# Moving the load and the product of one bias row in the opening of a two-layer graph network with an LSTM stage and attention

## The chip, the cores and the metric

The kernel runs on one core of a Trainium2 chip. The metric is the time of one execution on the device in microseconds (us), as the median of several runs. The engines are TensorE (PE, with its weight loads shown apart as PEld), VectorE (DVE), ScalarE (ACT), GpSimd (POOL) and SyncE (SP); SPq and ACTq are the instructions with which SP and ACT issue transfers.

## The reference

For 64 batches of 128 steps by 128 features (float32), with one adjacency matrix for all:

```
h = relu(adj @ (x @ Wg0 + bg0))
h = relu(adj @ (h @ Wg1 + bg1))
for p in 1..4:                       # windows of p steps
    last = lstm_last(Wih[p-1], Whh[p-1], ..., windows of h)
    h[:, last step of each window] = last
x = layernorm(x + h)
x = layernorm(x + attention(x, W, adj))   # 4 heads, masked where adj == 0
```

The part that matters here is the first line: the kernel computes adj @ x first, then multiplies with Wg0, and adds adj @ (bg0 in every row), which is a 128x128 matrix that is the same for every batch.

## The kernel before, in words

The work has three stages: the graph network with the first LSTM pass, the LSTM windows of 2 to 4 steps, and the attention. The change is in the first microseconds of the first stage.

The 64 batches are taken in 16 groups of four. `graph_schedule` runs one body for each group number g on every engine, the first eight written out, then a loop, then four more; each body works on several groups at once, one step of the pipeline each. On TensorE the body (`graph_body`, lines 701 to 710) is: `adj_x(g)` (adjacency times x, line 631), `times_wg1(g-2)` (lines 620 to 622), `turn_weights(g)` (transposes of one quad of LSTM weights, line 698, and for g = 1 of the summed LSTM biases, line 693), `adj_h(g-1)` (line 641), `times_wg0(g)` (line 654), `turn_biases(g)` (line 685), `pass1_gates(g-3)` (lines 620 to 622 again). `turn_biases` does something only for g = 0 and g = 1: it waits until the bias rows have landed and multiplies them with the transposed adjacency, into a bank of its own (bank 4 for g = 0).

Each engine works through its own list in order. The path of group 0 is: x lands (semaphore `x_in`), TensorE makes adj @ x, ScalarE copies it out (`copy_ax`, line 977), TensorE multiplies with Wg0 (`times_wg0`), VectorE copies the bias product to `bias0` (`keep_biases`, line 1208) and adds it (`add0`, line 1219), ScalarE applies relu (`relu0`, line 984), and TensorE makes adj @ h (`adj_h`, line 641). In `graph_body` of VectorE `keep_biases(g)` stands ahead of `add0(g)`. The transposed adjacency itself is made before all this (lines 614 and 1200).

`keep_busy(n)` (line 606) issues n transposes of the identity into a bank that is not read; seven stand before the adjacency's transpose, six behind it, and four in `times_wg0(0)`, ahead of the wait for Wg0 (line 649). All matmuls here are float32; each of 128x128 stands in the trace as two instructions, each transpose as one.

Transfers: SP issues the adjacency, x of group 0, the rows of bg0 (line 418), x of group 1, the first LSTM weights (line 423), the rows of bg1 (line 426), six shifted pieces of the adjacency (lines 429 and 430) and then x and weights of the later groups; x of group g waits until adj @ x of group g - 2 is done (line 414). ScalarE's list begins with four transfers (lines 965 to 968: Wg0, Wg1 and the two LSTM biases, which VectorE adds in line 1202), then the copy of the identity (line 970), ahead of which a table load stands in the trace. The rows of bg0 and bg1 are read with `partition_broadcast`: 512 bytes of memory go to each of 128 partitions.

Of the kernel before, what the change touches and what calls it, by code (L numbers as in the profile page):

```python
# [30 lines left out]
P = 128  # L31
# [90 lines left out]
def reach(engine, semaphore, count):  # L122

    if not isinstance(count, int) or count > 0:
        engine.wait_ge(semaphore, count)


def build(nc, x, adj, Wg0, bg0, Wg1, bg1, Wih, Whh, bih, bhh, Wqkv, out):
# [3 lines left out]
    with ExitStack() as ctx:  # L132
        def sem(name):
            return ctx.enter_context(nc.semaphore(name))

        def sb(stack, name, shape, dtype=F32):
            return stack.enter_context(nc.sbuf_tensor(name, shape, dtype))
# [61 lines left out]
        bg0_rows = sb(gcn_mem, "bg0_rows", [P, DIM])  # L199
# [60 lines left out]
        adj_in, shifted_in, wg0_in, wg1_in, bg0_in, bg1_in = (sem(s) for s in ("adj_in", "shifted_in", "wg0_in", "wg1_in", "bg0_in", "bg1_in"))  # L260
# [89 lines left out]
        def last_group(g):  # L350

            return isinstance(g, int) and g == GROUPS - 1
# [16 lines left out]
        def attention_schedule(body):  # L369
            for g in range(GROUPS + 2):  # L370
                body(g, g % 2)
# [10 lines left out]
        def normalised_by_scalar(g):  # L382

            return GROUPS - 3 <= g < LAST
# [16 lines left out]
        def exists(g):  # L401

            return not isinstance(g, int) or 0 <= g < GROUPS
# [4 lines left out]
        @block.sync  # L408
        def _(sp):
            sp.dma_start(adj_nat[:], adj).then_inc(adj_in, 16)  # L410

            def load_x(g, q):

                reach(sp, ax_mm, g - 1)
                sp.dma_start(xr[q][:], x_groups[g]).then_inc(x_in[q], 16)

            load_x(0, 0)
            sp.dma_start(bg0_rows[:], bg0.partition_broadcast(P)).then_inc(bg0_in, 16)
            load_x(1, 1)

            def load_weights(n):
                source, p = (Wih, n) if n < MAX_SKIP else (Whh, n - MAX_SKIP + 1)
                sp.dma_start(w_raw[:, n], source[p].rearrange("(q r) k -> r q k", r=P)).then_inc(w_in[n], 16)

            load_weights(0)
            sp.dma_start(bg1_rows[:], bg1.partition_broadcast(P)).then_inc(bg1_in, 16)
            for h in range(1, HEADS):
                shift = h * HEAD_DIM
                sp.dma_start(adj_shifted[shift:P, h - 1, :], adj[0:P - shift]).then_inc(shifted_in, 16)
                sp.dma_start(adj_shifted[0:shift, h - 1, :], adj[P - shift:P]).then_inc(shifted_in, 16)  # L430
            for g in range(2, GROUPS):
                load_x(g, g % 2)
                if g <= QUADS:
                    load_weights(g - 1)
                if g == QUADS + 1:
                    sp.dma_start(wqkv[:], Wqkv).then_inc(qkv_weights_in, 16)

            def load_again(g):
                if not exists(g):
                    return  # L440
                if g < 2:
                    sp.wait_ge(ax_mm, GROUPS)
                reach(sp, y_done, g - 1)
                sp.dma_start(xr[g % 2][:], x_groups[g]).then_inc(x_in[g % 2], 16)

            def store(g, q):
                if not exists(g):
                    return
                if normalised_by_scalar(g):
                    sp.wait_ge(scalar_res, g - (GROUPS - 3) + 1)  # L450
                else:
                    sp.wait_ge(res_done, g + 1)
                sp.dma_start(out_groups[g], res[q][:]).then_inc(stored[q], 16)

            for g in range(FIRST + 1):
                load_again(g)

            def body(g, q):
                load_again(g + FIRST + 1)

                if g - 3 < LAST - 1:
                    store(g - 3, (q + 1) % 2)

            attention_schedule(body)
            for i, half in enumerate(HALVES):
                sp.wait_ge(last_done, 1 + i)
                sp.dma_start(out_groups[LAST][:, half, :], res_last[:, half, :]).then_inc(last_stored, 16)
            sp.wait_ge(stored[0], 16 * (GROUPS // 2 - 1))
            sp.wait_ge(scalar_stored, 16)
            sp.wait_ge(stored[1], 16 * (GROUPS // 2 - 1))  # L470
            sp.wait_ge(last_stored, 16 * 2)
# [133 lines left out]
        def _(pe):  # L605
            def keep_busy(n):

                for _ in range(n):
                    pe.transpose(bank[:, W_BANK, 0:P], ident[:], ident[:])
# [14 lines left out]
            def adj_x(g, q):  # L624

                if not exists(g):
                    return
                pe.wait_ge(x_in[q], g * 8 + (16 - 8 * q))
                reach(pe, ax_copied, g)
                for b in range(GB):  # L630
                    mm = pe.matmul(bank[:, AX_BANK, b * P:(b + 1) * P], xr[q][:, b, :], adjT[:], start=True, stop=True)  # L631
                mm.then_inc(ax_mm, 1)

            def adj_h(g, q):

                if not exists(g):
                    return
                pe.wait_ge(h0_done, g + 1)
                reach(pe, ah_lo_done, g)
                for b in range(GB):  # L640
                    mm = pe.matmul(bank[:, AH_BANK, b * P:(b + 1) * P], h0[q][:, b, :], adjT[:], start=True, stop=True)  # L641
                mm.then_inc(ah_mm, 1)

            def times_wg0(g, q):

                if not exists(g):
                    return
                if isinstance(g, int) and g == 0:
                    keep_busy(4)
                    pe.wait_ge(wg0_in, 16)  # L650
                pe.wait_ge(ax_copied, g + 1)
                reach(pe, pre0_done, g)
                for b in range(GB):
                    mm = pe.matmul(bank[:, XW_BANK, b * P:(b + 1) * P], ax[q][:, b * P:(b + 1) * P], wg0[:], start=True, stop=True)  # L654
                mm.then_inc(xw_mm, 1)

            def times_wg1(g, q):

                if not exists(g):
                    return  # L660
                if isinstance(g, int) and g == 0:
                    pe.wait_ge(wg1_lo_done, 1)
                pe.wait_ge(ah_lo_done, g + 1)
                reach(pe, pre1_done, g)
                product(bank[:, HW_BANK, :], wg1_hi[:], wg1_lo[:], ah_hi[q][:], ah_lo[q][:], True, True).then_inc(hw_mm, 1)
# [12 lines left out]

            def turn_biases(g):

                if not isinstance(g, int) or g > 1:
                    return
                pe.wait_ge((bg0_in, bg1_in)[g], 16)
                left, right = ((adjT, bg0_rows), (bg1_rows, adjT))[g]
                pe.matmul(bank[:, BIAS_BANK[g], 0:P], left[:], right[:], start=True, stop=True).then_inc(prep_pe, 1)

            def turn_weights(g):
                n = weight_quad(g)
                if n is None:
                    return  # L690
                if n == 0:
                    pe.wait_ge(bias_sum, 1)
                    pe.transpose(bank[:, LSTM_BIAS_BANK, 0:4 * MAX_SKIP], b_sum[:],
                                 ident[0:4 * MAX_SKIP, 0:4 * MAX_SKIP]).then_inc(bias_mm, 1)
                pe.wait_ge(w_in[n], 16)
                reach(pe, w_lo_done, n)
                for k in QUARTERS:
                    mm = pe.transpose(bank[:, W_BANK, k * P:(k + 1) * P], w_raw[:, n, k, :], ident[:])
                mm.then_inc(wT_mm, 1)

            def graph_body(g, q):
                r = (q + 1) % 2
                adj_x(g, q)
                times_wg1(g - 2, q)
                turn_weights(g)
                adj_h(g - 1, r)
                times_wg0(g, q)
                turn_biases(g)
                if not last_group(g - 3):
                    pass1_gates(g - 3, r)  # L710

            graph_schedule(pe, graph_body)


# [248 lines left out]
        @block.scalar  # L963
        def _(act):
            act.dma_start(wg0[:], Wg0).then_inc(wg0_in, 16)
            act.dma_start(wg1[:], Wg1).then_inc(wg1_in, 16)
            act.dma_start(b_raw[:, 0, :], bih.rearrange("p (q r) -> (p q) r", r=P)).then_inc(lstm_biases_in, 16)
            act.dma_start(b_raw[:, 1, :], bhh.rearrange("p (q r) -> (p q) r", r=P)).then_inc(lstm_biases_in, 16)
# [603 lines left out]
```

## Time and profile before

| | |
|---|---|
| median of 3 runs | 472.36 us (471.91 to 472.67) |
| time of the profiled execution | 472.41 us |
| its span, first to last instruction | 470.5 us |
| mean granted clock of TensorE | 0.995 |
| PE busy | 450.2 us, 96% of the span, 3477 instructions |
| DVE busy | 363.9 us, 77% |
| ACT busy | 363.3 us, 77% |
| POOL busy | 229.7 us, 49% |

The profiled execution took 1.9 us more than its span. Busy shares are averages over the three stages. In the timeline a row gives start, duration, engine, line, operation and what is written and read; in brackets stands how long the engine was idle before and what released it. Matmuls are pipelined: the records of neighbouring ones overlap, so the distance between two starts tells the pace. A row of merged instructions (x8) runs from the first start to the last end.

### The profile page before, as it was taken

The numbers are of one execution on the slowest core, as the hardware profiler recorded it, in microseconds if no ns is written. First come the engines' busy times: TensorE is split into PE (matmuls) and PEld (weight loads), VectorE is DVE, ScalarE is ACT, GpSimd is POOL, SyncE is SP. The second block draws the span as 40 slices with busy tenths as digits, with TensorE's granted clock in tenths as the row PEclk, the third lists the DMA queues.
The fourth block names the chain that finished last, engine by engine and source line by source line (L and its number), as shares of the span: only waits on it lengthen the run. The fifth ranks groups of instructions, "written<-read, shape, count | busy, mean of one in ns | idle before, by whom it ended". The sixth has DMA issues, their size and how long they took to land.

```text
span 470.5 us, 9898 instructions
## 1 busy us (share of the span) xinstructions
PE 450.2 (96%) x3477; PEld 369.4 (78%) x3477; DVE 363.9 (77%) x771; ACT 363.3 (77%) x976; POOL 229.7 (49%) x258
## 2 busy tenths in 40 slices
PE   8999999999999999999999999997999999999972
PEld 7899899867777899999888878775777777777751
DVE  1787778887777777777665567757899999999776
ACT  3688888886676766666666756668999999999995
POOL 1033333455454534433332213332379999999855
PEclk9999999999999999999999999999999999999998
DMA  6322111100000000000000001000103113111003
GB/s 182 110 89 64 46 50 40 45 1 0 1 2 0 0 2 0 1 0 2 0 1 0 0 13 34 24 22 5 43 4 89 49 46 92 48 47 46 24 26 89
DMA packets 30508, 15.73 MB, mean 33 GB/s; under 512 B 1120, under 2 KB 30464, under 8 KB 30464
## 3 DMA queue, kind: packets, MB, share of 16 engines
q1 hardware_dynamic: 29584, 14.75, 11.1%
q8 instruction: 26, 0.43, 0.4%
q10 hardware_dynamic: 880, 0.41, 0.3%
q14 instruction: 18, 0.15, 0.1%
HBM read 10.96 MB, written 4.19 MB: 32 GB/s over the span
## 4 chain that ended last, share of the span: by engine, by line
PE 72%; ACT 14%; DVE 8%; issue 5%; POOL 0%; ACTq 0%; POOLq 0%; DVEq 0%
PE bank L620 17%; PE bank L621 17%; PE bank L622 17%; ACT probs L1106 10%; PE bank L833 4%; PE bank L654 3%; PE bank L631 3%; PE bank L641 3%; DVE neg_max L1324 2%; PE bank L762 2%; PE bank L847 1%; PE bank L822 1%; PE bank L891 1%; PE bank L773 1%; DVE x_rest L1370 1%
## 5 line engine op out<-in xcount | busy, mean ns | idle before, releaser
L1050 ACT ACTIVATE gate<-bank,gate_bias 128x512 f32<-128x512 f32 (+1 forms) x182 | 112.6, 665 | 22.2 <-PE bank L622 21.2
L1106 ACT ACTIVATE probs<-bank,neg_max 128x128 f32<-128x128 f32 x240 | 84.5, 404 | 4.9 <-DVE neg_max L1324 4.9
L512 POOL TENSOR_TENSOR cell<-gate,cell 128x512 f32<-128x512 f32 (+1 forms) x32 | 43.1, 1347 | 80.3 <-ACT gate L1050 80.1
L620 PE MATMUL bank<-state_hi,wih_lo 128*128 128x512 f32 (+1 forms) x182 | 71.6, 393 | 1.5 <-ACT gate L1005 0.9
L622 PE MATMUL bank<-state_hi,wih_hi 128*128 128x512 f32 (+1 forms) x182 | 70.9, 390 | 0.0
L621 PE MATMUL bank<-state_lo,wih_hi 128*128 128x512 f32 (+1 forms) x182 | 70.9, 390 | 0.0
L1059 ACT ACTIVATE cell_tanh<-cell 128x512 f32<-128x512 f32 (+1 forms) x50 | 30.6, 613 | 49.7 <-DVE cell L1302 45.0
L1106 ACT ACTIVATION_READ_ACCUMULATOR probs<-bank,neg_max 128x1 f32 x240 | 58.5, 244 | 0.0
L620 PE MATMUL bank<-hid_hi,whh_lo 128*128 128x512 f32 (+1 forms) x128 | 49.7, 389 | 0.0
L621 PE MATMUL bank<-hid_lo,whh_hi 128*128 128x512 f32 (+1 forms) x128 | 49.0, 383 | 0.0
L622 PE MATMUL bank<-hid_hi,whh_hi 128*128 128x512 f32 (+1 forms) x128 | 48.9, 382 | 0.0
L1324 DVE TENSOR_REDUCE neg_max<-bank 128x4 f32<-128x512 f32 x64 | 43.1, 677 | 6.4 <-PE bank L833 6.4
L491 POOL CAST state_hi<-state 128x512 fp32r<-128x512 f32 (+1 forms) x16 | 13.7, 856 | 60.3 <-DVE state L1260 60.3
L1310 DVE TENSOR_TENSOR hid<-gate,cell_tanh 128x512 f32<-128x512 f32 (+1 forms) x32 | 26.2, 818 | 21.0 <-ACT cell_tanh L1059 21.0
L620 PEld LDWEIGHTS bank<-state_hi,wih_lo 128*128 128x128 f32 x182 | 34.2, 188 | 9.7 <-ACT gate L1005 1.8
L564 POOL TENSOR_SCALAR res<-z,mv,rstd 128x128 f32<-128x128 f32 x52 | 41.3, 805 | 0.0
L621 PEld LDWEIGHTS bank<-state_lo,wih_hi 128*128 128x128 f32 x182 | 34.2, 188 | 6.9 <-issue 0.2
L622 PEld LDWEIGHTS bank<-state_hi,wih_hi 128*128 128x128 f32 x182 | 34.2, 188 | 6.9
L1005 ACT ACTIVATE gate<-bank,gate_bias 128x512 f32<-128x512 f32 x48 | 32.3, 687 | 6.2 <-PE bank L622 6.1
L847 PEld LDWEIGHTS bank<-ident,probs 128*128 128x128 f32 x240 | 28.3, 143 | 8.5 <-issue 7.9
L1299 DVE TENSOR_TENSOR in_cell<-gate 128x512 f32<-128x512 f32 (+1 forms) x32 | 21.6, 676 | 17.2 <-ACT gate L1050 17.2
L847 PE MATMUL bank<-ident,probs 128*128 128x128 f32 x240 | 33.7, 274 | 0.0
(146 smaller groups left out, 1071.1 us busy)
## 6 DMA issues: line engine op xcount, KB each, us to landing
xr<-in_x SPq DMA_DIRECT2D x32, 256.0 KB, 2.9
out_dram<-res SPq DMA_DIRECT2D x14, 256.0 KB, 2.8
w_raw<-in_L_gnn_Wih SPq DMA_DIRECT2D x4, 256.0 KB, 4.0
w_raw<-in_L_gnn_Whh SPq DMA_DIRECT2D x3, 256.0 KB, 3.2
out_dram<-res_last SPq DMA_DIRECT2D x2, 128.0 KB, 2.5
out_dram<-xr ACTq DMA_DIRECT2D x1, 256.0 KB, 3.0
wqkv<-in_L_gnn_W SPq DMA_DIRECT2D x1, 192.0 KB, 4.2
wg<-in_L_gnn_Wg ACTq DMA_DIRECT2D x2, 64.0 KB, 2.6
```

Of the source, the lines that this page charges most:

```text
L512: pool.tensor_tensor(c, columns(gate[j.turn][GATE_F], j.p), c, ALU.mult).then_inc(kept_done, 1)
L564: last = pool.tensor_scalar(res[q][:, b, :], z[q][:, b, :], mv2[q][:, b, 0:1], rstd2[q][:, b:b + 1], ALU.subtract, ALU.mult)
L620: pe.matmul(out_bank, lo, x_hi, start=first, stop=False)
L621: pe.matmul(out_bank, hi, x_lo, start=False, stop=False)
L622: return pe.matmul(out_bank, hi, x_hi, start=False, stop=last)
L847: mm = pe.transpose(bank[:, PT_BANK[h % 2], batch(b)], probs[h][:, b, :], ident[:])
L1005: act.activation(gate1[q][n][:], bank[:, GATE1_BANK[n], :], GATE_FUNCTION[k], bias=gate_bias[:, k:k + 1]).then_inc(gate1_done, 1)
L1050: act.activation(columns(gate[j.turn][k], p), columns(bank[:, j.banks + k, :], p), GATE_FUNCTION[k], bias=gate_bias[:, 4 * (p - 1) + k:4 * ...
L1059: act.activation(columns(cell_tanh[j.turn], p), columns(cell[j.side], p), ACT.Tanh).then_inc(tanh_done, 1)
L1106: e = act.activation(probs[h][:, b, :], bank[:, S_BANK[h], batch(b)], ACT.Exp, bias=neg_max[:, h, b:b + 1], accum_out=den[q][:, b * HEADS ...
L1310: dve.tensor_tensor(full, o_, columns(cell_tanh[j.turn], p), ALU.mult).then_inc(hid_done, 1)
L1324: dve.tensor_reduce(neg_max[:, h, :], bank[:, S_BANK[h], :].rearrange("i (b j) -> i b j", b=GB), AX_X, ALU.max, negate=True).then_inc(max_ ...
```

## The change

The transfer of bg0's rows goes from SP's list (between x of groups 0 and 1) to ScalarE's (between Wg0 and Wg1). The product of the transposed adjacency with these rows goes from behind the first product with Wg0 to ahead of it, behind the filler transposes, of which two instead of four are left there. The place of bg1's product is the same as before.

```diff
@@ block.sync
             load_x(0, 0)
-            sp.dma_start(bg0_rows[:], bg0.partition_broadcast(P)).then_inc(bg0_in, 16)
             load_x(1, 1)
@@ times_wg0
                 if isinstance(g, int) and g == 0:
-                    keep_busy(4)
+                    keep_busy(2)
+                    turn_biases(0)
                     pe.wait_ge(wg0_in, 16)
                 pe.wait_ge(ax_copied, g + 1)
@@ turn_biases
-                if not isinstance(g, int) or g > 1:
-                    return
                 pe.wait_ge((bg0_in, bg1_in)[g], 16)
@@ graph_body of TensorE
                 times_wg0(g, q)
-                turn_biases(g)
+                if isinstance(g, int) and g == 1:
+                    turn_biases(1)
@@ block.scalar
             act.dma_start(wg0[:], Wg0).then_inc(wg0_in, 16)
+            act.dma_start(bg0_rows[:], bg0.partition_broadcast(P)).then_inc(bg0_in, 16)
             act.dma_start(wg1[:], Wg1).then_inc(wg1_in, 16)
```

## Rows read from the trace of the kernel before

**Rows 1.** Busy time of the engines by stretch, in us from the span's start.
```profile
core 0: us, PE busy (x) PEld busy (x) DVE busy (x) ACT busy (x) POOL busy (x), PEclk, DMA share, GB/s
...
6.00:7.50 1.50, 1.17 (x11) 0.96 (x10) 0.06 (x1) 0.58 (x1) 0.00 (x0) 1.00 0.38 99
...
30.00:60.00 30.00, 30.00 (x205) 27.16 (x204) 23.87 (x35) 25.75 (x47) 10.77 (x10) 1.00 0.22 65
```

**Rows 2.** The chain of waits in the opening: start us, us, what.
```profile
6.13 0.59 ACT ax L977
...
6.86 1.13 PE bank L654 x8
7.99 0.24 PE bank L685 x2
8.25 0.30 DVE bias L1208
8.58 0.70 DVE pre L1219
9.30 0.64 ACT h L984
...
9.98 1.16 PE bank L641 x8
```

**Rows 3.** Timeline of the opening, PE's matmuls.
```profile
5.93 0.60 PE L609 MATMUL bank<-ident 128*128 128x128 f32 x4
6.86 1.13 PE L654 MATMUL bank<-wg,ax 128*128 128x128 f32 x8 [0.33 <-ACT ax L977]
7.83 0.39 PE L685 MATMUL bank<-bg_rows,adjT 128*128 128x128 f32 x2
8.05 1.06 PE L631 MATMUL bank<-adjT,xr 128*128 128x128 f32 x8
...
9.20 0.66 PE L698 MATMUL bank<-ident,w_raw 128*128 128x128 f32 x4
```

**Rows 4.** Timeline of the opening, PE's weight loads.
```profile
4.55 1.36 PEld L631 LDWEIGHTS bank<-adjT,xr 128*128 128x128 f32 x8 [0.19 <-issue]
...
9.98 0.97 PEld L641 LDWEIGHTS bank<-adjT,h 128*128 128x128 f32 x8 [0.37 <-ACT h L984]
...
17.40 0.19 PEld L620 LDWEIGHTS bank<-ah_hi,wg_lo 128*128 128x128 f32 x1 [0.32 <-DVE ah_lo L1226]
```

**Rows 5.** Timeline of the opening, SP's and ScalarE's transfer issues and ScalarE's first work.
```profile
1.18 0.45 ACTq L966 DMA_DIRECT2D wg<-in_L_gnn_Wg  x1
...
1.66 0.50 SPq L418 DMA_DIRECT2D bg_rows<-in_L_gnn_bg  x1
...
2.68 1.28 ACT L970 ACT_TABLE_LOAD   x1 [2.68 <-issue]
...
7.02 0.43 SPq L415 DMA_DIRECT2D xr<-in_x  x1
```

**Rows 6.** DMA issues from 1.15 to 1.65 us: last column is us to landing.
```profile
xr<-in_x SPq DMA_DIRECT2D x1, 256.0 KB, 3.3
wg<-in_L_gnn_Wg ACTq DMA_DIRECT2D x1, 64.0 KB, 3.1
```

**Rows 7.** DMA issues from 2.10 to 2.60 us (bg0's is from 1.66).
```profile
xr<-in_x SPq DMA_DIRECT2D x1, 256.0 KB, 4.1
bg_rows<-in_L_gnn_bg SPq DMA_DIRECT2D x1, 64.0 KB, 3.9
...
state<-in_L_gnn_bhh ACTq DMA_DIRECT2D x1, 8.0 KB, 3.5
```

**Rows 8.** DMA issues from 3.10 to 3.60 us (the first row's is from 2.67).
```profile
w_raw<-in_L_gnn_Wih SPq DMA_DIRECT2D x1, 256.0 KB, 4.8
bg_rows<-in_L_gnn_bg SPq DMA_DIRECT2D x1, 64.0 KB, 6.2
```

**Rows 9.** DMA queue of SP, 3.0 to 3.5 us: packets, MB, share of 16 engines.
```profile
q1 hardware_dynamic: 227, 0.12, 76.0%
```

## The prediction

> **What bounds the kernel now.** I read the windows first, to see which engine a saved moment must come from, then the chain of waits in the opening, then the timeline around it, and last the transfers. The windows show TensorE busy for all 30.00 us of the stretch from 30 to 60, but for only 1.17 of 1.50 us from 6.0 to 7.5 [rows 1]: behind the opening it has no gap, in the opening it has a few. So this kernel is a queue of TensorE work that starts late by what the opening costs. The chain of waits names that cost [rows 2]: ScalarE copies adj @ x from 6.13, TensorE multiplies with Wg0 from 6.86 to 7.99, makes the bias product, VectorE copies it at 8.25, adds it at 8.58, ScalarE's relu runs at 9.30, and adj @ h starts at 9.98. Two links of it, the bias product and its copy, need nothing of group 0. The reader is to see in the timeline that TensorE was idle 0.33 us ahead of the product with Wg0 [rows 3], and its weight load 0.37 us ahead of adj @ h [rows 4]. The second is the gap that the change can close. The last wait that the weight-load view shows in this part is 0.32 us at 17.40 [rows 4]; it hangs on a chain through VectorE and ScalarE that itself starts from TensorE's work after 9.98, so it moves along and takes nothing back.
>
> **The bias product, moved.** It is two instructions with 0.22 us from its first start to the next group's first start (7.83 to 8.05, [rows 3]). At its new place it stands behind two fillers instead of four. Four fillers start 5.93 and end 6.53, at 0.11 to 0.15 us each [rows 3], so the two removed give back 0.22 to 0.30 us and the product takes 0.22. TensorE is then through at about 6.5 as now, and Wg0's product starts at 6.86, set by ScalarE's copy (6.13 + 0.59 = 6.72, [rows 2]). Cost: nothing, covered by the 0.33 us gap. Without that cover it would be 0.22 us.
>
> **The copy of the bias product on VectorE, moved.** 0.30 us [rows 2]. It now runs at about 6.6 to 6.9. VectorE's list ahead of it holds only the sum of the LSTM biases, which waits for their transfer. That transfer is issued at about 2.2 and takes 3.5 us [rows 7], landing near 5.7; behind one more issue on ScalarE, 0.50 us [rows 5], it lands near 6.2. The copy is then done by about 7.0, and the addition can't start before 8.0. Cost: nothing, with 1.0 us of cover.
>
> **The chain of group 0.** The addition starts 0.04 us behind the end of Wg0's product, at 7.99 + 0.04 = 8.03 instead of 8.58 (the distance is like that from 7.99 + 0.24 = 8.23 to 8.25 in [rows 2]). That is 0.55 us earlier: 0.24 of the product and about 0.31 of the copy. Relu follows at 8.75 and ends at 9.38, so adj @ h could start at 9.43 by its data.
>
> **TensorE's own list up to there.** adj @ x of group 1 starts 0.22 us earlier, and so do the transposes of the weights: 9.20 - 0.22 = 8.98. Four of them pace at 0.11, so TensorE is free for adj @ h at 8.98 + 0.44 = 9.42 to 9.44 [rows 3]. Data and engine come to the same moment: 9.44 against 9.98, **0.54 us gained**. Nothing late is left behind it: x of group 1 landed near 2.2 + 4.1 = 6.3 and now, issued in bg0's place, near 5.8 [rows 5, 7]; the first LSTM weights landed at 2.67 + 4.8 = 7.5 and now near 7.0 [rows 8], before 8.98.
>
> **SP's queue.** It loses one issue of 0.50 us [rows 5]. Everything behind it comes up to 0.5 us earlier: bg1's rows, which took 6.2 us and landed at about 9.4 [rows 8] for a use behind 11, and x of group 2, issued at 7.02 [rows 5] with its condition met since about 6.1, so it really is the queue that is late there. All of these are early enough today, so this earns nothing by itself, but it keeps their distance from a TensorE that is 0.54 us ahead.
>
> **ScalarE's queue.** One issue more, 0.50 us. The table load moves from 2.68 to 3.2 and ends at about 4.5 [rows 5]; the small copy behind it ends by 4.8, and the next work is the copy at 6.13 [rows 2]. Cost: nothing, with 1.3 us of cover. Wg1 lands 0.5 later, near 4.8 instead of 1.18 + 3.1 = 4.3 [rows 5, 6], for a use behind 10.
>
> **x of group 0: the cost that I can't read off.** It is issued at about 1.2 and takes 3.3 us, so it lands at 4.5 [rows 6], and the first weight load from it starts at 4.55 after 0.19 us of idle time [rows 4]: its landing is what TensorE waits for. Today it shares the engines with Wg1, issued at the same moment on the other queue and landed at 4.3 [rows 5, 6]. After the change it shares them with bg0's rows, the same 64 KB, and Wg1 comes 0.5 us behind, in the place of two transfers of 8 KB. Below: at most the 0.19 us idle time can be gained, if bg0's reads of one row are cheaper. Above: 227 packets took 76.0% of 16 engines for 0.5 us [rows 9], 0.027 us each, so the 128 packets of 64 KB are 128 x 0.027 / 16 = 0.21 us, if all of them come ahead of x's last. I take 0.04 us, near zero, because the first 64 KB beside x are only exchanged for others and Wg1 starts when x is mostly through.
>
> What stands against the change in the Trainium skill (DMA: Bandwidth & Descriptors, Queues, rings and completion order, and Issuing engines are not separate DMA queues) is that transfers of SP and ScalarE run on the same 16 engines, which take turns between the queues packet by packet: the other queue saves issue time only, and bg0's packets, today behind x, would now cut in among x's. The rows of this case can't show the turns. By that rule alone the sum would be smaller by the 0.21 us above.
>
> **The sum.** 0.24 + 0.31 - 0.01 (engine against data) - 0.04 = 0.50 us. The profiled execution took 472.41 us for a span of 470.5; 472.41 - 0.50 = 471.91. The median of the runs, 472.36, lies 0.05 below the profiled one, so I forecast 471.9 for the median. A measurement of this kernel tells about 0.2%, 0.94 us, from no change. The step is half of that.
>
> **Rivals.**
> - *Forecast, chance 0.66:* 0.4 to 0.6 us gained, 471.8 to 472.0.
> - *x of group 0 lands later, 0.16:* by the taking of turns, 0.1 to 0.21 us of the gain goes, and 0.3 to 0.4 is left: 472.0 to 472.1. For it speaks that TensorE already waits for this landing [rows 4]; against it, that as many bytes share the engines today [rows 6]. The opposite, an earlier landing, gives up to 0.54 + 0.19 = 0.73 us: 471.6. It has 0.05.
> - *bg0's rows land late, slower, 0.07:* the new place waits for them ahead of Wg0's product. Transfers of this kind took 3.9 us [rows 7] and 6.2 us [rows 8]. Issued at 1.18 they land at 5.1 or at 7.4. TensorE is ready for them at about 6.3, and up to 6.6 a delay is hidden. From there each 0.1 us costs 0.1, and from 6.6 + 0.54 = 7.15 on the kernel is slower than before. At 7.4 the loss is 0.8 - 0.54 = 0.25 us: 472.6. Against it: the slow one was queued behind three more transfers, while here only Wg0 is ahead. Adjacent in queue and size is Wg1, 3.1 us [rows 6].
> - *The gain is not carried, 0.06:* a wait later in the first stage that doesn't hang on TensorE, so that 0 to 0.2 us is left: 472.2 to 472.4. [Rows 1] speak against it: without a gap, TensorE's queue passes a shift on whole.
>
> **How the numbers follow.** Gains of 0.3 to 0.73 us hold 0.87 of the chance, 471.6 to 472.1. The medians scatter too: the three runs span 0.76 us, so I add some 0.2 us below, and above I reach to the slow landing's 472.6. Range 471.4 to 472.6. Faster by over 0.2% (below 471.4) needs more than any case gives, so scatter only: 0.06. Slower by over 0.2% (above 473.3) needs a landing later than any seen: 0.02. The rest, 0.92, is within 0.2%.
>
> **What would show it.** Right: bias product behind two fillers at about 6.2, its copy on VectorE before 7.0, the addition 0.04 us behind Wg0's product, adj @ h at about 9.45, and TensorE busy without a gap from 18 on. x of group 0 at 4.5 to 4.6. Wrong: Wg0's product later than 6.9 with an idle TensorE ahead of bg0's product (late rows), adj @ x starting well behind 4.6 (taking of turns), an adj @ h at 9.45 but a total that has not moved (gain not carried), or a total over 1 us away in either direction, for which I have no mechanism.

## The result, and the profile after

The changed kernel takes 474.31 us in the median of 6 runs (473.68 to 475.69), the kernel before 472.41 us (471.91 to 473.03, 6 runs): a ratio of 1.0044 with a 95% interval of 1.0033 to 1.0054. It is slower by 1.9 us (0.44%), where 0.5 us less was forecast, and its runs spread over 2.0 us instead of 1.1. The profiled execution is the slowest of the six, 475.69 us for a span of 473.9; it lies 3.28 us above the profiled one of before (472.41).

The timeline of the changed kernel, TensorE's matmuls in the opening, answers to [rows 3] (lines 630, 640, 683 and 696 are 631, 641, 685 and 698 of before; the row of 3.28 are the six fillers behind the adjacency's transpose):

```profile
3.28 1.49 PE L608 MATMUL bank<-ident 128*128 128x128 f32 x6
6.21 2.05 PE L630 MATMUL bank<-adjT,xr 128*128 128x128 f32 x8 [1.45 <-DMA xr<-in_x]
8.05 0.63 PE L608 MATMUL bank<-ident 128*128 128x128 f32 x2
8.48 0.64 PE L683 MATMUL bank<-bg_rows,adjT 128*128 128x128 f32 x2
9.03 2.05 PE L654 MATMUL bank<-wg,ax 128*128 128x128 f32 x8
10.86 1.79 PE L630 MATMUL bank<-adjT,xr 128*128 128x128 f32 x8
...
12.75 0.66 PE L696 MATMUL bank<-ident,w_raw 128*128 128x128 f32 x4
...
13.24 1.06 PE L640 MATMUL bank<-adjT,h 128*128 128x128 f32 x8
```

In the kernel before, the same part reads:

```profile
1.52 1.75 PE L609 MATMUL bank<-ident 128*128 128x128 f32 x7 [1.52 <-POOL ident L478]
...
3.27 1.49 PE L609 MATMUL bank<-ident 128*128 128x128 f32 x6
4.58 1.52 PE L631 MATMUL bank<-adjT,xr 128*128 128x128 f32 x8
```

Two things are to be seen. TensorE is idle for 1.45 us until x of group 0 has landed: adj @ x starts at 6.21 instead of 4.58. And the eight instructions of adj @ x take 2.05 us together, and so do the eight of the product with Wg0, which took 1.13 before [rows 3]: TensorE goes at half the pace until about 12.5 us. This pace does not begin behind the gap. The fillers show it in both kernels from the first one on (the six from 3.27 us on start 0.21 us apart); the kernel before leaves it in the middle of adj @ x, at about 5.4 us, and the changed one 7 us later. So adj @ h of group 0 starts at 13.24 instead of 9.98, 3.26 us later, and the whole execution is 3.28 us longer: nothing else of note is lost or won.

The transfers issued from 1.15 to 1.65 us and from 1.65 to 2.10 us in the changed kernel (last column: us to landing), which answer to [rows 6] and [rows 7]:

```profile
xr<-in_x SPq DMA_DIRECT2D x1, 256.0 KB, 4.9
bg_rows<-in_L_gnn_bg ACTq DMA_DIRECT2D x1, 64.0 KB, 4.7
...
xr<-in_x SPq DMA_DIRECT2D x1, 256.0 KB, 6.7
wg<-in_L_gnn_Wg ACTq DMA_DIRECT2D x1, 64.0 KB, 6.5
```

x of group 0 takes 4.9 us instead of 3.3, x of group 1 6.7 instead of 4.1, Wg1 6.5 instead of 3.1. All three are late beside bg0's rows. The queues in the stretch from 3.2 to 4.6 us show it as a lack of traffic (packets, MB, share of 16 engines; q1 is SP's, q10 ScalarE's), in the changed kernel:

```profile
DMA packets 340, 0.17 MB, mean 120 GB/s; under 512 B 12, under 2 KB 340, under 8 KB 340
...
q1 hardware_dynamic: 231, 0.12, 29.3%
q10 hardware_dynamic: 109, 0.05, 28.3%
```

and in the kernel before:

```profile
DMA packets 752, 0.35 MB, mean 253 GB/s; under 512 B 61, under 2 KB 752, under 8 KB 752
...
q1 hardware_dynamic: 583, 0.28, 71.3%
q10 hardware_dynamic: 169, 0.07, 17.7%
```

Packets of both queues take 57.6% of the engines' time (29.3 + 28.3) and no more than 340 get through, against 752 in 89.0%. The engines are not full although transfers are in flight on both queues; what holds them up between packets is in no view.

### The profile page after: what moved, and what is told of

It is laid out like the page before. It is cut to its first block, busy times and chain, and to the rows that moved or that the text cites. A ratio compares the mean times of both kernels' runs of the same rounds, so it can differ in the third digit from the quotient of the medians.

```text
span 473.9 us, 9894 instructions
## 1 busy us (share of the span) xinstructions
PE 452.5 (95%) x3475; PEld 371.6 (78%) x3475; DVE 364.0 (77%) x771; ACT 363.8 (77%) x976; POOL 229.8 (48%) x258
## 3 DMA queue, kind: packets, MB, share of 16 engines
HBM read 10.96 MB, written 4.19 MB: 32 GB/s over the span
## 4 chain that ended last, share of the span: by engine, by line
PE 72%; ACT 14%; DVE 8%; issue 5%; DMA 1%; SPq 0%; ACTq 0%; DVEq 0%
PE bank L619 17%; PE bank L620 17%; PE bank L621 17%; ACT probs L1106 10%; PE bank L832 4%; PE bank L630 3%; PE bank L654 3%; PE bank L640 3%; DVE neg_max L1324 2%; PE bank L761 2%; PE bank L846 1%; PE bank L821 1%; PE bank L890 1%; DMA xr<-in_x 1%; PE bank L772 1%
## 5 line engine op out<-in xcount | busy, mean ns | idle before, releaser
L846 PEld LDWEIGHTS bank<-ident,probs 128*128 128x128 f32 x240 | 28.3, 143 | 8.5 <-issue 7.9
```

Of the source, the lines that this page charges most:

```text
L846: mm = pe.transpose(bank[:, PT_BANK[h % 2], batch(b)], probs[h][:, b, :], ident[:])
```

## The experiments

Theory A: bg0's rows are one row of 512 bytes, read 128 times; while these reads are under way all engines that share in them get little done, and now they run beside x of group 0. Rival B: any 64 KB that takes turns with x. Rival C: x of group 1 close behind x of group 0. Rival D: the wait at the product's new place. Rival E: something of bg0's own.

Each experiment ran beside the kernel before on the same chip; the third column is the median of before there, so a difference is to be taken within a row. The last three columns are of the profiled execution: the starts of adj @ x and adj @ h of group 0, and its time.

| kernel | median us | before beside it, us | ratio to before (95%) | adj @ x starts | adj @ h starts | profiled us |
|---|---|---|---|---|---|---|
| before |  |  | | 4.58 | 9.98 | 472.41 |
| changed | 474.31 | 472.41 | 1.0044 (1.0033 to 1.0054) | 6.21 | 13.24 | 475.69 |
| load_only | 474.56 | 472.63 | 1.0037 (1.0023 to 1.0051) | 5.76 | 12.26 | 474.79 |
| product_only | 472.25 | 472.63 | 0.9991 (0.9982 to 1.0) | 4.77 | 9.62 | 472.20 |
| plain_source | 472.18 | 472.63 | 0.9994 (0.9985 to 1.0002) | 4.56 | 9.41 | 471.74 |
| fill_gap | 473.43 | 472.63 | 1.0019 (1.001 to 1.0028) | 6.48 | 10.96 | 473.28 |
| one_row | 474.25 | 472.39 | 1.0029 (1.0017 to 1.0042) | 6.21 | 10.76 | 473.06 |
| own_row | 472.31 | 472.39 | 0.9993 (0.9984 to 1.0002) | 4.58 | 10.04 | 472.58 |
| last_in_queue | 474.47 | 472.39 | 1.0036 (1.0023 to 1.005) | 4.85 | 11.65 | 473.93 |
| wg1_last | 471.95 | 472.39 | 0.9991 (0.9982 to 0.9999) | 4.55 | 9.89 | 472.37 |
| row_sums | 472.22 | 472.87 | 0.9987 (0.9978 to 0.9995) | 4.84 | 10.05 | 472.22 |
| swapped_x | 475.5 | 472.87 | 1.0056 (1.0042 to 1.007) | 6.54 | 12.68 | 475.19 |
| after_again | 474.41 | 472.87 | 1.0033 (1.0022 to 1.0043) | 5.86 | 12.17 | 474.64 |

**The two halves of the change.** First the transfer alone (load_only):

```diff
 sp:   load_x(0, 0)
-      sp.dma_start(bg0_rows[:], bg0.partition_broadcast(P))...
       load_x(1, 1)
 act:  act.dma_start(wg0[:], Wg0)...
+      act.dma_start(bg0_rows[:], bg0.partition_broadcast(P))...
       act.dma_start(wg1[:], Wg1)...
```

> The kernel before with only the transfer of bg0's rows moved to ScalarE's queue; product and fillers stay at their old places. Theory A (the 128 reads of bg0's one row hold up x of group 0, which now shares the engines with them): x of group 0 lands near 6.1 us instead of 4.5, and the whole slowdown is here already, 1.5 to 3 us slower than before. Rival D (the cost is the wait at the product's new place ahead of Wg0's product): x lands at 4.5 and the time is that of before.

Measured: x of group 0 took 4.4 us and adj @ x starts at 5.76. The median is 1.93 us above before, against 1.90 for the whole change. The slowdown is the transfer's. Then the product alone (product_only):

```diff
 (the changed kernel)
 sp:   load_x(0, 0)
+      sp.dma_start(bg0_rows[:], bg0.partition_broadcast(P))...
       load_x(1, 1)
 act:  act.dma_start(wg0[:], Wg0)...
-      act.dma_start(bg0_rows[:], bg0.partition_broadcast(P))...
```

> The change without its transfer: bg0's rows stay in SP's queue between x of groups 0 and 1, the product stands ahead of Wg0's product behind two fillers. Theory A: x of group 0 lands at 4.5, bg0's rows at 5.6, adj @ h of group 0 starts near 9.45 instead of 9.98 and the time is 0.3 to 0.6 us below before, 471.8 to 472.1 where before gives 472.4. Rival D: slower than before by over 1 us.

Measured: x lands after 3.4 us, adj @ h starts at 9.62, and the median is 0.38 us below that of before on the same chip, at the edge of what the runs can tell (the interval ends at 1.0). Its timeline, TensorE:

```profile
4.77 1.44 PE L631 MATMUL bank<-adjT,xr 128*128 128x128 f32 x8
...
6.26 0.39 PE L684 MATMUL bank<-bg_rows,adjT 128*128 128x128 f32 x2
6.97 1.13 PE L655 MATMUL bank<-wg,ax 128*128 128x128 f32 x8 [0.33 <-ACT ax L977]
...
9.62 1.16 PE L641 MATMUL bank<-adjT,h 128*128 128x128 f32 x8
```

The bias product fits into the gap, and the 0.33 us of waiting ahead of Wg0's product are still there: it costs nothing, as the prediction had it. With this D is out: the product stands at its new place and the kernel is not slower.

**What the transfer must be to do harm.** The same place in the same queue, but 128 different rows (plain_source):

```diff
-            act.dma_start(bg0_rows[:], bg0.partition_broadcast(P))...
+            act.dma_start(bg0_rows[:], Wg1)...
```

> The changed kernel, but bg0's tile is filled from the 128x128 weight Wg1 instead of one row read 128 times: the same 64 KB into the same tile in the same place of the same queue, 128 different rows of memory (the bias that is added is then another one). Theory A (reads of one row): x of group 0 lands at 4.5 again, adj @ h at 9.45, 0.3 to 0.6 us faster than before. Rival B (any 64 KB that takes turns with x holds it up) and rival C (x of group 1 close behind x of group 0 on SP's queue holds it up): x lands at about 6.1 as in the changed kernel, 1.5 to 3 us slower than before.

Measured: x of group 0 lands after 3.2 us, the stand-in for bg0's rows after 3.1, x of group 1, issued as close behind as in the changed kernel, after 3.9. From 3.2 to 4.6 us the queues of this kernel moved:

```profile
DMA packets 950, 0.46 MB, mean 332 GB/s; under 512 B 43, under 2 KB 950, under 8 KB 950
```

That is nearly three times what passed in the changed kernel (340 packets), at the same place and with the same bytes asked for. The time is 0.45 us below before. B and C fall: here too 64 KB on the other queue and x of group 1 close behind are beside x of group 0. TensorE's timeline of this kernel is the one that the prediction drew:

```profile
4.56 1.44 PE L630 MATMUL bank<-adjT,xr 128*128 128x128 f32 x8
...
6.05 0.39 PE L683 MATMUL bank<-bg_rows,adjT 128*128 128x128 f32 x2
6.76 1.13 PE L654 MATMUL bank<-wg,ax 128*128 128x128 f32 x8 [0.33 <-ACT ax L977]
...
9.41 1.16 PE L640 MATMUL bank<-adjT,h 128*128 128x128 f32 x8
```

One row of another tensor instead (one_row):

```diff
-            act.dma_start(bg0_rows[:], bg0.partition_broadcast(P))...
+            act.dma_start(bg0_rows[:], Wg1[0:1].to_broadcast([P, DIM]))...
```

> The changed kernel with bg0's tile filled from the first row of Wg1, read 128 times (the bias that is added is another one). Theory A (many reads of the same 512 bytes are slow, whatever tensor they belong to): x of group 0 lands near 6.1 us and the time is that of the changed kernel, 1.5 to 2.2 us above before. Rival E (it is something of bg0's own, as where it lies in memory): x lands at 4.5, 0.3 to 0.6 us below before as with an ordinary 64 KB source.

Measured: x takes 4.9 us, adj @ x starts at 6.21 exactly as in the changed kernel, and 456 packets pass from 3.2 to 4.6 us. It isn't bg0's own place in memory; E is out. The median is 1.86 us above before. And 16 rows, each read 8 times in a row, meant to give each of the 16 engines a row of its own (own_row):

```diff
-            act.dma_start(bg0_rows[:], bg0.partition_broadcast(P))...
+            act.dma_start(bg0_rows[:], Wg1[0:16].unsqueeze(1).to_broadcast([16, 8, DIM]))...
```

> The changed kernel with bg0's tile filled from the first 16 rows of Wg1, each read 8 times in a row, so that the 16 engines read 16 rows instead of all the same one (the bias that is added is another one). If theory A's slowness is 16 engines meeting at one row, x lands at 4.5 to 4.9 and the time is at or below that of before (up to 0.5 us below). If it is the repetition as such, also within one engine, x lands near 6 and the time is 1.5 to 2 us above before.

Measured: x takes 3.3 us, adj @ x starts at 4.58, 910 packets pass, and the median is that of before (0.08 us below). Reading a row again and again does no harm while there are 16 rows; 128 reads of a single one do. That the engines meet at that row fits; which row each engine reads is not in the trace, so it stays the likely reading. The profile shows another thing:

```profile
4.58 2.04 PE L630 MATMUL bank<-adjT,xr 128*128 128x128 f32 x8
```

adj @ x is at half pace here with TensorE at work from 1.52 us on and x in time, and adj @ h starts at 10.04 where plain_source had 9.41. So the moment at which TensorE leaves the half pace varies between executions, with the same work on TensorE and x landing at the same time.

**At another time.** The kernel before with the transfer last in ScalarE's queue (last_in_queue):

```diff
-            sp.dma_start(bg0_rows[:], bg0.partition_broadcast(P))...   # between x of groups 0 and 1
             act.dma_start(b_raw[:, 1, :], bhh...)...
+            act.dma_start(bg0_rows[:], bg0.partition_broadcast(P))...
```

> The kernel before with bg0's transfer last in ScalarE's queue instead of second; product and fillers at their old places. Theory A: the slow reads then start near 4.5 us, when x of group 0 is through, so x lands at 4.5 and adj @ x starts as before; x of group 1 now shares with them and lands nearer 7.5 than 6.3, still ahead of its use at 8.0. Time within 0.5 us of before, against +1.9 us with the transfer second in the same queue. If a transfer of ScalarE's queue were slow for itself at any place, x of group 0 would be late here too.

Half of this held. x of group 0 took 3.5 us and adj @ x starts at 4.85, so it isn't ScalarE's queue as such. But the time is 2.1 us above before, not within 0.5:

```profile
4.85 1.46 PE L630 MATMUL bank<-adjT,xr 128*128 128x128 f32 x8
...
9.39 0.49 PE L684 MATMUL bank<-bg_rows,adjT 128*128 128x128 f32 x2 [1.18 <-DMA bg_rows<-in_L_gnn_bg]
```

Here TensorE waits 1.18 us for bg0's rows themselves. They took 6.6 us, issued at 2.74, while bg1's rows were issued at 2.75 on the other queue: two one-row transfers at once. This is the prediction's slower rival, which the change itself did not meet (4.7 us, landed at 5.9, ahead of its late use).

**The half pace.** The changed kernel with TensorE kept at work until x is there (fill_gap):

```diff
-            keep_busy(6)
+            keep_busy(16)
             pe.wait_ge(adjT_done, 1)
```

> The changed kernel with 16 fillers instead of 6 ahead of adj @ x of group 0, so that TensorE has work until x lands near 6.1. If the idle 1.5 us ahead of it is what keeps TensorE at 0.21 us per product until 12.5 us, the pace is 0.11 us from about 5.5 us on, adj @ h starts near 11.5 and the time is 1 to 1.6 us below that of the changed kernel in the profile, some 0.9 to 1.6 us above before: what is left is the late landing alone. If the pace has nothing to do with the gap, the time is that of the changed kernel, 1.9 us above before in the median.

```profile
3.28 3.37 PE L608 MATMUL bank<-ident 128*128 128x128 f32 x16
6.48 1.06 PE L630 MATMUL bank<-adjT,xr 128*128 128x128 f32 x8
...
10.96 1.16 PE L640 MATMUL bank<-adjT,h 128*128 128x128 f32 x8
```

x again takes 4.9 us and adj @ x starts 0.27 us later than in the changed kernel, yet takes 1.06 us instead of 2.05. The median is 0.80 us above before, 0.1 below the lower end of what was expected, and the 11 runs lie within 0.84 us of each other. The fillers themselves are at half pace until about 6.3 us, and the work behind them is not. The gap ahead of adj @ x is what the long half pace comes from. It doesn't have to follow: in the profile of one_row TensorE had the same 1.45 us of idle time and then took 1.13 us for adj @ x:

```profile
6.21 1.13 PE L630 MATMUL bank<-adjT,xr 128*128 128x128 f32 x8 [1.45 <-DMA xr<-in_x]
...
10.76 1.16 PE L640 MATMUL bank<-adjT,h 128*128 128x128 f32 x8
```

Its 11 runs fall into two groups, five from 472.82 to 473.06 and six from 474.25 to 475.06 us; the profiled one (473.06) is of the first. That the second group had the long half pace is likely, but none of it was profiled. A second profile of the changed kernel (after_again) lies between:

> The changed kernel once more, for a second profile beside the same runs of before: x of group 0 lands at 5.7 to 6.3 us; the moment from which TensorE runs at 0.11 us per product is open between 6 and 12.5 us, and adj @ h starts between 10.7 and 13.2 accordingly. Time 1.5 to 2.2 us above before in the median.

```profile
5.86 2.05 PE L630 MATMUL bank<-adjT,xr 128*128 128x128 f32 x8 [1.09 <-DMA xr<-in_x]
...
8.67 1.98 PE L654 MATMUL bank<-wg,ax 128*128 128x128 f32 x8
10.49 1.06 PE L630 MATMUL bank<-adjT,xr 128*128 128x128 f32 x8
...
12.17 1.16 PE L640 MATMUL bank<-adjT,h 128*128 128x128 f32 x8
```

The half pace ends at about 10.4 us here, and adj @ h and the time (474.64) are earlier by 1.07 and 1.05 us than in the first profile. x of group 0 was also 0.35 us earlier (4.5 us to landing). The median is 1.54 us above before.

**A late x by its place in the queue.** x of groups 0 and 1 swapped in the kernel before (swapped_x); x of group 0 is then issued at 2.2 us, close behind bg0's rows, as x of group 1 is in the kernel before:

```diff
-            load_x(0, 0)
+            load_x(1, 1)
             sp.dma_start(bg0_rows[:], bg0.partition_broadcast(P))...
-            load_x(1, 1)
+            load_x(0, 0)
```

> The kernel before with x of groups 0 and 1 swapped in SP's queue, so that x of group 0 is late with nothing else changed: it lands near 6.3, 1.8 us later than before, and TensorE is idle for 1.5 us ahead of it. If a late x of group 0 is all that the change costs, this kernel is slower by at least 1.8 us, and by up to 1.8 + 1.9 us where TensorE's pace of 0.21 us per product lasts beyond it: 2 to 3 us above before in the median, with a scatter of over 1.5 us between runs. If the pace plays no part, 1.8 us with the scatter of before (1.2 us).

Measured: x of group 0 took 4.2 us, which is what x of group 1 took in that place (4.1 [rows 7]); 2.6 us above before, with a spread of 2.4 us over 6 runs.

```profile
6.54 2.04 PE L631 MATMUL bank<-adjT,xr 128*128 128x128 f32 x8 [1.77 <-DMA xr<-in_x]
...
9.35 1.33 PE L654 MATMUL bank<-wg,ax 128*128 128x128 f32 x8
```

A late x of group 0, here from the order of the queue, gives both parts: the lateness, 6.54 - 4.58 = 1.96 us, and beyond it the half pace, to 12.68 - 9.98 = 2.70 us at adj @ h.

**Better versions.** Product moved, transfer left, and Wg1 last in ScalarE's queue (wg1_last):

```diff
 (product_only)
-            act.dma_start(wg1[:], Wg1)...          # second
+            act.dma_start(wg1[:], Wg1)...          # last of four
```

> The version with only the product moved (bg0's transfer on SP's queue between x of groups 0 and 1) and Wg1's transfer last in ScalarE's queue, so that x of group 0 shares the engines with less. Theory: x of group 0 lands 0.1 to 0.3 us earlier than 4.5, TensorE is then bound by its fillers at about 4.4, adj @ h starts at 9.25 to 9.45, and the time is 0.5 to 0.8 us below before. Rival: what comes beside x doesn't matter as long as it isn't the one-row reads; the time is that of the version with only the product moved, 0.4 us below before.

Measured: x took 3.0 us, against 3.3 and 3.4 with Wg1 beside it (before, product_only), yet adj @ x starts at 4.55, bound by the fillers and then slow (1.91 us) in the profile. 0.44 us below before, where 0.5 to 0.8 was expected, against 0.38 for product_only: the earlier landing brings nothing that the runs can tell. And no one-row broadcast at all (row_sums):

```diff
-            act.dma_start(bg0_rows[:], bg0.partition_broadcast(P))...
+            act.dma_start(bg0_row[:], bg0.partition_broadcast(1))...      # likewise bg1
-            keep_busy(6)
+            keep_busy(3)
             pe.wait_ge(adjT_done, 1)
+            pe.matmul(bank[0:1, LSTM_BIAS_BANK, 0:P], ones[:], adjT[:], ...)
+            keep_busy(1)
...
-                left, right = ((adjT, bg0_rows), (bg1_rows, adjT))[g]
+                left, right = ((adj_sums, bg0_row), (bg1_row, adj_sums))[g]
```

> The changed kernel without any one-row broadcast: bg0 and bg1 are read once (512 bytes into one partition), TensorE makes the row sums of the adjacency once, and each bias product is the outer product of row sums and bias row. Theory A: with no repeated reads x of group 0 lands at 4.4 to 4.6, the bias product runs ahead of Wg0's product at about 6.2, adj @ h starts at 9.4 to 9.6, and the time is 0.4 to 0.8 us below before. If it were not the repeated reads, x would land near 6 again and the time be 1.5 to 2 us above before.

Measured: x took 3.3 us; 0.65 us below before (ratio 0.9987, 0.9978 to 0.9995). This is faster than both kernels, clearly below the changed one and just measurably below the one before. In its profile adj @ h starts only at 10.05, not at 9.4 to 9.6, because the half pace lasted through adj @ x (1.80 us); that execution took 472.22.

## Why the prediction was wrong

**Where it failed: the term for x of group 0.** The prediction took 0.04 us and put the upper end at 0.21 us, pricing bg0's 128 packets like others [rows 9] "because the first 64 KB beside x are only exchanged for others". They are not alike. The landing moved by 4.9 - 3.3 = 1.6 us, nearly eight times that upper end (1.1 and 1.2 us in the profiles of load_only and after_again). plain_source shows that the argument holds for ordinary rows (3.2 us), one_row and own_row that the single row is what breaks it. The rows to warn were there: bg1's transfer took 6.2 us [rows 8], and from 6.5 to 8.0 us, with it under way, the queue of the kernel before moved 85 GB/s. The prediction read the 6.2 us only as bg0's own lateness, the slower rival, and explained it by the transfers ahead of it. It did not ask what such a transfer does to its neighbours. The prediction said that slower by over 0.2% needs "a landing later than any seen"; 6.2 us had been seen, for a one-row transfer. The rival of turns named the right victim, x of group 0, at an eighth of the price. For ordinary rows its price was about right: without Wg1's 64 KB beside it, x took 3.0 us instead of 3.3 to 3.4 (wg1_last).

**A second term was missing: TensorE's pace behind an idle gap.** 1.45 us of idle time were followed by more work at half pace. It is worth 10.96 against 13.24 us at adj @ h between fill_gap and the changed kernel's first profile, and 473.43 against 474.31 us between their medians. fill_gap is 0.80 us above before, the changed kernel 1.9 and in the second measurement 1.54: so about 0.8 us are what is left of the late landing after the product's gain, and 0.7 to 1.1 us is the pace. The split is rough: fill_gap starts adj @ x 0.27 us later than the changed kernel, and runs all of it at the full pace, which the kernel before doesn't. The timeline of before had a hint: the six fillers ahead of x took 1.49 us, four later ones 0.60 [rows 3], and the prediction used only the later figure.

**What held.** The bias product behind two fillers costs nothing. From the start of Wg0's product to that of adj @ h, 3.12 us in the kernel before, product_only and plain_source both take 2.65: 0.47 us gained of the 0.54 worked out. The rest is the addition, which follows Wg0's product by 0.11 us in both (by 0.10 in the changed kernel, 11.08 to 11.18), where 0.04 was taken. So adj @ h at 9.41 in plain_source, for a forecast of 9.44, is partly luck: Wg0's product started 0.10 us earlier than forecast, because adj @ x took 1.44 us instead of 1.52, and that hid the addition's 0.07. The cover of 1.0 us for the copy of the bias product was too large as well: VectorE's sum of the LSTM biases ahead of it waits for a transfer that landed at about 7.4 in plain_source, not at 6.2, and the copy ended at 7.88, 0.12 us ahead of the addition; in the changed kernel it ended at 9.83, ahead of an addition that was late itself. In the medians the moved product gives 0.38 us (product_only) and 0.45 us (plain_source), with intervals that reach 1. And an opening's shift is carried whole: over the 13 profiles the time follows the start of adj @ h, from 9.41 and 471.74 to 13.24 and 475.69, that is 3.83 us against 3.95.

**Why the range missed it.** The upper bound for the only landing that TensorE waits for came from the mean time of ordinary packets; the rows that show a slow transfer of the same kind should have set it.

## What to carry to other kernels

A transfer that reads one row of memory into all 128 partitions was not a small one here, whatever its bytes: keep it off the other queue beside a transfer that is waited for (issued behind x of group 0 in the same queue it left x at 3.0 to 3.4 us), or read the row once and spread it with a product. Before moving a transfer, look at how long its kind takes to land in the trace and at what the traffic does around it, and price its neighbours by that. And when a start of work becomes later, price the engine's pace behind the gap beside the gap itself.

## What the runs showed of the hardware

- 128 reads of the same 512 bytes let few packets of all queues through from 3.2 to 4.6 us: 340 to 377 with bg0's row (four profiles, 120 to 132 GB/s) and 456 with a row of Wg1 (158 GB/s), where 128 different rows let 950 (332 GB/s) and 16 rows of 8 reads each 910 (315 GB/s).
- The Trainium skill (DMA: Bandwidth & Descriptors, Issuing engines are not separate DMA queues) says that the transfers of all issuing engines share 16 DMA engines and interleave. The traces agree: bg0's rows on ScalarE's queue hold up x on SP's (4.9 us instead of 3.3). With ordinary rows sharing is cheap: x took 3.2 us beside 64 KB of Wg1's rows (plain_source) and 3.0 us without them (wg1_last).
- Two one-row transfers at once took 6.6 and 7.1 us to land (last_in_queue); bg1's rows as the only such transfer took 4.8 and 4.3 us (plain_source, own_row).
- TensorE was at half pace from its first work on in all 13 profiles (fillers 0.21 us apart). It left it at 5.2 to 7.4 us where it had no idle time of over 0.5 us ahead of adj @ x, and at about 9.7 (load_only), 9.8 (swapped_x), 10.4 (after_again) and 12.5 us (the changed kernel) behind a gap of 0.99 to 1.77 us; in one_row it had left it at the end of such a gap.
- The granted clock stands at 1.00 in every stretch of these openings, and falls only near the end (0.50 from 470 us on in the changed kernel): here the figure does not show the half pace, the duration of eight equal instructions (2.05 against 1.06 to 1.13 us) does. That the factor is two fits the two levels of TensorE's clock, 1.2 and 2.4 GHz. The Trainium skill (TensorE: Matmul & The Clock Gate, What's actually happening) has the low level as the default, which activity releases. The runs agree in that every profile starts at the half pace and fill_gap, busy throughout, is at the full one when x lands.
